# Attention over an image on eight cores: one bound for q, k and v, another order of the work ahead of the first scores

**Profile.** The page is one execution under the profiler, slowest core; times in us unless marked ns, Lnnn a source line. Parts: engine busy times, 40 slices in busy tenths (PEclk is TensorE's granted clock), DMA queues, the critical chain, the costliest instruction groups (busy, mean ns, idle before and its releaser), DMA issues.

```text
span 434.3 us, 10474 instructions; the slowest of 8 cores (432.5 to 434.3 us)
## 1 busy us (share of the span) xinstructions
PE 410.5 (95%) x3324; PEld 268.6 (62%) x3324; DVE 368.6 (85%) x626; ACT 317.0 (73%) x608; POOL 64.9 (15%) x66
## 2 busy tenths in 40 slices
PE   3778898999999999999999999999999999999995
PEld 1444355665666666666666666666666666666664
DVE  4986786998888999899988998899889998976655
ACT  4738657787887677776877687767777777778893
POOL 5555664112310000000100010001000000000000
PEclk9896999999999999999999999999999999999999
DMA  7700100000000020001100020001000200011201
GB/s 189 240 3 9 37 2 2 2 0 2 2 2 2 0 62 15 2 2 37 38 2 2 20 57 0 2 20 57 2 2 0 76 2 2 2 38 39 72 2 38
DMA packets 9314, 11.75 MB, mean 27 GB/s; under 512 B 3340, under 2 KB 4334, under 8 KB 9262
## 3 DMA queue, kind: packets, MB, share of 16 engines
q1 hardware_dynamic: 9074, 10.89, 9.1%
q10 hardware_dynamic: 188, 0.19, 0.2%
HBM read 7.81 MB, written 3.15 MB: 25 GB/s over the span
## 4 chain that ended last, share of the span: by engine, by line
PE 82%; DVE 8%; issue 4%; DMA 2%; ACT 1%; SPq 1%; DVEq 0%; ACTq 0%
PE acc_bank L615 28%; PE s_bank L590 12%; PE s_bank L578 12%; PE m_bank L496 12%; PE s_bank L579 12%; DVE part_max L906 4%; DVE x_part_max L928 2%; DMA x_stage<-x_parts 2%; PE y_bank L663 1%; PE y_bank L665 1%; PE y_bank L664 1%; PE y_bank L651 1%; DVE p_lo L1025 1%; DVE x_lo L952 1%; DMA k_hi<-max_rows 0%
## 5 line engine op out<-in xcount | busy, mean ns | idle before, releaser
L815 ACT ACTIVATE p_hi<-s_bank 128x512 f16<-128x512 f32 x255 | 151.5, 594 | 87.3 <-PE s_bank L590 87.0
L1025 DVE TENSOR_TENSOR p_lo<-s_bank,p_hi 128x512 f16<-128x512 f32 x247 | 169.3, 685 | 36.8 <-ACT s_bank L823 35.4
L906 DVE TENSOR_REDUCE part_max<-m_bank 128x1 f32<-128x512 f32 x256 | 172.9, 680 | 13.6 <-PE m_bank L496 12.7
L823 ACT ACTIVATE s_bank<-s_bank 128x512 f32<-128x512 f32 x247 | 147.4, 597 | 0.0
L615 PE MATMUL acc_bank<-v_ops,p_hi 128*128 128x193 f16 x1024 | 145.7, 246 | 0.0
L615 PE MATMUL acc_bank<-v_ops,p_lo 128*128 128x97 f16 x1024 | 139.9, 207 | 0.2 <-DVE p_lo L1025 0.2
L615 PEld LDWEIGHTS acc_bank<-v_ops,p_lo 128*128 128x128 f16 x1024 | 98.8, 97 | 16.1 <-issue 4.8
L615 PEld LDWEIGHTS acc_bank<-v_ops,p_hi 128*128 128x128 f16 x1024 | 100.0, 98 | 13.0 <-issue 0.7
L496 PE MATMUL m_bank<-q_hi,k_hi 96*128 96x512 f16 x256 | 97.9, 385 | 5.3 <-DVE part_max L906 2.8
L590 PE MATMUL s_bank<-k_hi,q_hi 98*128 98x512 f16 x255 | 97.0, 380 | 1.3 <-DMA k_hi<-max_rows 1.3
L578 PE MATMUL s_bank<-k_lo,q_hi 96*128 96x512 f16 x255 | 96.7, 379 | 0.0
(11 more groups left out here) (161 smaller groups left out, 270.2 us busy)
## 6 DMA issues: line engine op xcount, KB each, us to landing
x_stage<-x_parts SPq DMA_DIRECT2D x16, 256.0 KB, 7.4
y_sb<-x SPq DMA_DIRECT2D x8, 384.0 KB, 3.6
y<-y_sb SPq DMA_DIRECT2D x14, 192.0 KB, 2.1
y<-y_sb SPq DMA_DIRECT2D x4, 96.0 KB, 1.9
k_hi<-max_rows SPq DMA_DIRECT2D x18, 1.0 KB, 2.0
w_in<-w_parts ACTq DMA_DIRECT2D x1, 144.0 KB, 3.0
w_in<-w_parts SPq DMA_DIRECT2D x1, 144.0 KB, 3.1
k_hi<-k_hi SPq DMA_DIRECT2D x1, 96.0 KB, 2.1
```

The lines of the kernel that those rows point to most:

```text
L815: nc.scalar.activation(p_hi[:, g % P_RING, :], s, ACT.Exp, bias=P_SHIFT, scale=exp_scale)
L823: nc.scalar.activation(full, s, ACT.Exp, bias=P_SHIFT, scale=exp_scale).then_inc(p_done, 1)
L906: nc.vector.tensor_reduce(part_max[:, kt, qb:qb + 1], m_bank[number % M_RING][:, :], axis=AX.X, op=ALU.max).then_inc(max_taken, 1)
L1025: nc.vector.tensor_tensor(p_lo[:, g % P_RING, :], s_bank[g % S_RING][:, :], p_hi[:, g % P_RING, :], ALU.subtract).then_inc(p_lo_done, 1)
```

**Starting point.**

| what | value |
|---|---|
| time, median of 3 runs | 436.26 us (436.15 to 436.42) |
| the profiled execution: its own time | 435.96 us |
| its span, slowest core | 434.3 us (cores: 432.5 to 434.3) |
| PE busy | 410.5 us (95%) |
| DVE busy | 368.6 us (85%) |
| ACT busy | 317.0 us (73%) |
| POOL busy | 64.9 us (15%) |
| chain that ended last | PE 82%, DVE 8%, issue 4%, DMA 2%, ACT 1% |
| PE busy tenths, first 8 of 40 slices of 10.9 us | 3 7 7 8 8 9 9 9 |
| PE clock tenths, same slices | 9 8 9 6 9 9 9 9 |

**Reference program.**

```python
# x: (8, 192, 64, 64) f32; Wt: (288, 192), bt: (288,), Wd: (192, 96), bd: (192,)
LATENT = 96
N = H * W                                                    # 4096
t = einsum('bchw,oc->bohw', x, Wt) + bt[None, :, None, None]
Q, V, K = t[:, :96], t[:, 96:192], t[:, 192:]                # each (B, 96, N)
score = einsum('bcq,bck->bqk', Q, K) / sqrt(96)
index = softmax(score, axis=1)                               # over the queries
out = einsum('bcq,bqk->bck', V, index)
out = einsum('bchw,oc->bohw', out, Wd) + bd[None, :, None, None]
return out + x
```

**Patch.** One bound, from the largest weight and the largest bias of all three kinds, takes the place of one each for q, v and k; the factor C goes from separate instructions into a constant of the scales. GpSimd no longer fills the two constant rows of q: it fills a 2x512 tile, and a DMA spreads that over the rows. GpSimd's other fills move ahead of its low halves of x, and its low half of a chunk (from chunk 1 on) waits for VectorE's of the same chunk (chunks 6 and 7 only for that of chunk 5). On VectorE the bounds of the weights come after chunk 0, the low halves of chunks 6 and 7 come after the maximum of x, and the low halves of k0 and q0 come later among the maxima. On TensorE the statistics are turned and spread after v5, tile q1 comes before v3 and q2 before v5, tiles q4 to q7 are made in two parts with a product for the maxima between, and a product for the maxima goes ahead of k1.

```diff
+                    sp.wait_ge(row_const_set, 1)
+                    rows = q_hi[L:LS, :].rearrange("r (j n) -> r j n", n=CHUNK)
+                    sp.dma_start(rows, row_const[:, :].unsqueeze(1).broadcast_to([2, CHUNKS, CHUNK]))\
+                        .then_inc(q_rows_in, 16)
             sp.dma_start(wd_in[:, :], wd).then_inc(wd_landed, 16)
             sp.wait_ge(tile_hi_done, 1)
             sp.dma_start(k_hi[0:L, pass_cols(1)], k_hi[0:L, pass_cols(0)]).then_inc(keys_again, 16)
...
             nc.gpsimd.memset(stats[:, :], 0.0).then_inc(columns_set, 1)
+            nc.gpsimd.memset(row_const[:, :], 2.0 ** ROW_LOG).then_inc(row_const_set, 1)
             pool.wait_ge(columns_set, 2)
+            nc.gpsimd.memset(stats[:, 2:3], LEAST).then_inc(columns_set, 1)
+            pool.wait_ge(columns_set, 3)
             nc.gpsimd.memset(x_lo[R:RB, :, 1, :].bitcast(F32), 1.0).then_inc(x_ones_set, 1)
+            pool.wait_ge(x_ones_set, 1)
+            nc.gpsimd.memset(v_ops[:, :, L:L + 1], 1.0).then_inc(columns_set, 1)
+            pool.wait_ge(columns_set, 4)
+            nc.gpsimd.memset(minus_row[L:LS, :], -2.0 ** ROW_LOG).then_inc(columns_set, 1)
+            pool.wait_ge(columns_set, 5)
+
             for j in range(CHUNKS):
                 pool.wait_ge(x_hi_done, 2 * j + 1)
-                if j == 0:
-                    pool.wait_ge(x_ones_set, 1)
+                if j >= 1:
+                    pool.wait_ge(xb_lo_done, min(j + 1, CHUNKS - 2))
                 nc.gpsimd.tensor_tensor(x_lo[:, j, 0, :], x_stage[:, j, 0, :], x_hi[:, j, 0, :], ALU.subtract)\
                     .then_inc(xa_lo_done, 1)
             pool.wait_ge(xa_lo_done, CHUNKS)
-            nc.gpsimd.memset(v_ops[:, :, L:L + 1], 1.0).then_inc(columns_set, 1)
-            pool.wait_ge(columns_set, 3)
-            nc.gpsimd.memset(q_hi[L:LS, :], 2.0 ** ROW_LOG).then_inc(columns_set, 1)
-            pool.wait_ge(columns_set, 4)
-            nc.gpsimd.memset(minus_row[L:LS, :], -2.0 ** ROW_LOG).then_inc(columns_set, 1)
-            pool.wait_ge(columns_set, 5)
             def copy_lo(u):
...
+                return (m_bank[i % M_RING] if kind == "v" else tile_bank(kind, i))[0:L, :]
+
+            def begin_tile(kind, i):
                 s = slice(KINDS.index(kind) * L, (KINDS.index(kind) + 1) * L)
                 first = (kind, i) == ("v", 0)
+                o = tile_out(kind, i)
...
                 else:
...
+                first = (kind, i) == ("v", 0)
+                o = tile_out(kind, i)
                 if first:
                     pe.wait_ge(w_lo_done, 2)
                 pe.wait_ge(x_hi_done, 2 * i + 2)
@@ -532,13 +554,13 @@
             def turn_stats():
...
                 pe.wait_ge(ident_in, 16)
-                pe.wait_ge(columns_set, 2)
-                pe.wait_ge(stat_done, 5)
+                pe.wait_ge(columns_set, 3)
+                pe.wait_ge(stat_done, 3)
                 nc.tensor.transpose(y_bank[:, 0:P], stats[:, :], ident[:, :]).then_inc(stat_turned, 1)
             def spread_stats():
...
                 pe.wait_ge(scale_step, 2)
-                nc.tensor.matmul(y_bank[:, P:P + 7], ones[:, :], stat_diag[:, :], start=True, stop=True)\
+                nc.tensor.matmul(y_bank[:, P:P + 3], ones[:, :], stat_diag[:, :], start=True, stop=True)\
                     .then_inc(stat_spread, 1)
             def turn_v(i):
...
             make_tile("v", 3)
-            make_tile("q", 1)
             make_tile("v", 4)
+            make_tile("q", 2)
             make_tile("v", 5)
-            make_tile("q", 2)
+            turn_stats()
+            spread_stats()
             make_tile("v", 6)
-            turn_stats()
             make_tile("q", 3)
-            spread_stats()
             make_tile("v", 7)
             max_product(0, 0)
             max_product(0, 1)
             turn_v(0)
             max_product(0, 2)
-            make_tile("q", 4)
+            begin_tile("q", 4)
             max_product(0, 3)
+            end_tile("q", 4)
             max_product(0, 4)
-            make_tile("q", 5)
+            begin_tile("q", 5)
             max_product(0, 5)
+            end_tile("q", 5)
             max_product(0, 6)
             turn_v(1)
             max_product(0, 7)
-            make_tile("q", 6)
+            begin_tile("q", 6)
             max_product(1, 0)
+            end_tile("q", 6)
             max_product(1, 1)
-            make_tile("q", 7)
+            begin_tile("q", 7)
             max_product(1, 2)
+            end_tile("q", 7)
+            max_product(1, 3)
             make_tile("k", 1)
-            max_product(1, 3)
             for g0 in range(0, TILES, 2):
...
-                scale = to_half[:, 1:2]
+                if i == 0:
+                    act.wait_ge(scale_step, V_HALVES_KNOWN)
+                scale = v_to_half[:, :]
                 nc.scalar.activation(v_ops[:, i * KT:(i + 1) * KT, 0:L], src, ACT.Copy, scale=scale)\
                     .then_inc(v_hi_done, 1)
                 if i >= 1:
...
-            for i in range(CHUNKS - 2, CHUNKS):
-                v_to_sbuf(i)
+            v_to_sbuf(CHUNKS - 2)
             act.wait_ge(scale_step, HALVES_KNOWN)
             tile_hi("k", 0)
             tile_hi("q", 0)
+            v_to_sbuf(CHUNKS - 1)
             tile_hi("q", 1)
             tile_hi("q", 2)
             turned_v_hi(0)
...
-
                 dve.wait_ge(wa_landed, 16)
-                w = w_in[:, 0:2, :].rearrange("p i (s l) -> p s i l", s=3)
-                nc.vector.tensor_reduce(w_max[:, :], w, axis=AX.XY, op=ALU.max, apply_absolute_value=True)\
-                    .then_inc(bound_part, 1)
-                b = bias_in[R:RB, :].rearrange("p (s l) -> p s l", s=3)
-                nc.vector.tensor_reduce(b_max[R:RB, :], b, axis=AX.X, op=ALU.max, apply_absolute_value=True)\
-                    .then_inc(bound_part, 1)
-                dve.wait_ge(bound_part, 2)
-                dve.wait_ge(columns_set, 2)
-                for at in range(3):
-                    less = 2.0 ** (QK_TOP_LOG - V_TOP_LOG) if KINDS[at] == "v" else 1.0
-                    nc.vector.tensor_scalar(stats[:, 1 + at:2 + at], w_max[:, at:at + 1], float(C) * less, None,
-                                            ALU.mult).then_inc(bound_part, 1)
-                    last = nc.vector.tensor_scalar(stats[R:RB, 4 + at:5 + at], b_max[R:RB, at:at + 1], LEAST, less,
-                                                   ALU.max, ALU.mult)
-                    last.then_inc(stat_done, 1)
+                dve.wait_ge(columns_set, 3)
+                nc.vector.tensor_reduce(stats[:, 1:2], w_in[:, 0:2, :], axis=AX.XY, op=ALU.max,
+                                        apply_absolute_value=True).then_inc(stat_done, 1)
+                nc.vector.tensor_reduce(stats[R:RB, 2:3], bias_in[R:RB, :], axis=AX.X, op=ALU.max,
+                                        apply_absolute_value=True).then_inc(stat_done, 1)
             def xb_lo(j):
                 dve.wait_ge(x_hi_done, 2 * j + 2)
@@ -953,9 +970,8 @@
                     .then_inc(xb_lo_done, 1)
             def x_all_maximum():
-                dve.wait_ge(bound_part, 5)
                 dve.wait_ge(x_max_done, CHUNKS)
-                nc.vector.tensor_reduce(stats[:, 0:1], x_part_max[:, :], axis=AX.X, op=ALU.max).then_inc(stat_done, 2)
+                nc.vector.tensor_reduce(stats[:, 0:1], x_part_max[:, :], axis=AX.X, op=ALU.max).then_inc(stat_done, 1)
             def find_scales():
...
                     .then_inc(scale_step, 1)
                 dve.wait_ge(stat_spread, 1)
-                nc.vector.tensor_copy(stat_all[:, :], y_bank[:, P:P + 7]).then_inc(scale_step, 1)
+                nc.vector.tensor_copy(stat_all[:, :], y_bank[:, P:P + 3]).then_inc(scale_step, 1)
                 dve.wait_ge(scale_step, 3)
-                nc.vector.scalar_tensor_tensor(bound[:, :], stat_all[:, 1:4], stat_all[:, 0:1], stat_all[:, 4:7],
+                nc.vector.scalar_tensor_tensor(bound[:, :], stat_all[:, 1:2], stat_all[:, 0:1], stat_all[:, 2:3],
                                                ALU.mult, ALU.add).then_inc(scale_step, 1)
                 dve.wait_ge(scale_step, 4)
...
-                nc.vector.tensor_scalar(v_power[:, :], bound[:, 1:2], 2.0 ** -QK_TOP_LOG, None, ALU.mult)\
+                nc.vector.tensor_scalar(v_to_half[:, :], inverse_bound[:, :], 2.0 ** (V_TOP_LOG - C_LOG), None, ALU.mult)\
+                    .then_inc(scale_step, 1)
+                nc.vector.scalar_tensor_tensor(s_scale[:, :], bound[:, :], SCALE * 2.0 ** (2 * C_LOG - 2 * QK_TOP_LOG),
+                                               bound[:, :], ALU.mult, ALU.mult).then_inc(scale_step, 1)
+                nc.vector.tensor_scalar(v_power[:, :], bound[:, :], 2.0 ** (C_LOG - V_TOP_LOG), None, ALU.mult)\
                     .then_inc(scale_step, 1)
             def held_lo(kind, i):
                 u = QK.index((kind, i))
```

(85 more changed lines are left out.)

**Effect.** Slower: a run takes 0.67% more time than it did.

The changed kernel takes 439.14 us (median of 6 runs, 437.85 to 439.90) where the kernel before takes 436.19 us (6 runs, 435.95 to 436.42): ratio 1.0067, 95% interval 1.0051 to 1.0082. That is 2.95 us slower; 432.6 us had been forecast.

The account below looks back on a forecast made before the run. VectorE was taken to set the pace up to the scales, TensorE in the passes behind. Savings of 1.2, 1.0 and 1.5 us made 3.7, with zero behind the scales: 436.26 - 3.7 = 432.6 us, 430.6 to 435.0 us 8 times in 10.

Parts of the forecast that it names:

- Ahead of the scales: 3.7 us less: From the first chunk of x to the scales, three things leave VectorE's path, together 3.7 us.
- The term of 1.2 us: Before the scales: small statistics operations from 14.16 to 15.44 us give way to two reductions, saving about 1.2 us.
- The term of 1.5 us: Before the scales: without GpSimd's fill of q's rows, the 128x7 scaling falls from 1.69 to about 0.2 us.
- The term of 1.0 us: VectorE's low halves of x: ordering GpSimd behind them saves 1.0 and 0.55 us, of which 1.0 counted as lasting.
- Behind the scales: zero, give or take 1.5 us: Stage behind the scales: earlier products for the maxima against later maxima and three moved tiles, priced at zero, give or take 1.5 us.
- seen as 0.75 us: Behind the scales: both low halves of q stand ahead of the next maxima, 0.75 us more there.
- Products come between the parts of q4 to q7, and VectorE takes them earlier: Behind the scales: products for the maxima between tile parts are taken earlier by VectorE; no separate size given.
- Three tiles behind the spreading: v6, q3 and v7 follow the spread of the statistics, in front of the first maxima; no separate size given.
- likely again, only earlier: TensorE still idles before the spread of the statistics, so a slow-clock stretch was likely, only earlier; no separate size given.
- The strongest slower way that the forecast named, 437.1 us: GpSimd's low halves late, v6, q3, v7 at halved clock, q's low halves delaying maxima: 3.7 us eaten, 0.8 us more.
- The passes behind keep their length: Passes behind the first stages: bound by TensorE, unchanged in length, so the end moves by what the start moves.

**Why the prediction was wrong.**

The main cause of the 2.95 us is TensorE's and VectorE's new order just ahead of the first scores: tiles q4 to q7 in parts, a product for the maxima ahead of k1, and the low halves of k0 and q0 later among the maxima. With that late half of the change alone the kernel before became 3.7 us slower (440.26 us); with the other, early half alone (one bound, q's rows by DMA, GpSimd's wait, the statistics behind v5) it took 436.5 us, the time of before. Within it, TensorE's last steps decide: with VectorE's order as before, putting back tile q7 whole and k1 ahead of the twelfth product brought 439.24 us down to 436.32 us. Neither q7 whole alone (439.54 us) nor VectorE's order alone (439.24 us) did that; which of the rest, k1's place or the sum of them, is needed was not separated.

The forecast was 432.6 us, by 3.7 us less ahead of the scales and nothing, give or take 1.5 us, behind them.

- **Ahead of the scales: 3.7 us less.** The spreading of the statistics starts 3.18 us earlier on average over the cores, near the forecast, but two of the forecast's three terms were mis-sized, and that the sum came near is luck. The term of 1.2 us for the small operations on the bounds holds: 1.28 us of them are gone. The term of 1.5 us was for the scaling, which took 1.69 us and ended as GpSimd's fill of q's rows ended. That was so on core 0 alone; on the seven others the scaling took 0.23 us before as after, and from the turning to the spreading of the statistics 1.67 us pass before and 1.95 after. The term of 1.0 us, for low halves of x held beside GpSimd, was core 0's too: there those of chunks 2 to 5 took 4.71 us together and take 3.7 now, but as the mean of the eight cores they took 3.67 us before and 3.70 after. They had taken 0.67 or about 1.2 us in turn; now each takes 0.92, as the next one begins while GpSimd is at work. What stood in no term made up for it: the low half of chunk 6 went behind the maximum of x, which gives 1.12 us, and most of another 1.1 us comes from the two remaining reductions, which moved in part into a time in which VectorE had waited for a chunk of x. GpSimd's wait alone wasn't tried.
- **Behind the scales: zero, give or take 1.5 us.** This is the step that failed. From the spreading to the first scores the mean over the cores went from 17.35 to 21.85 us, 4.5 us more. The spreading gained 3.18 us, and 0.62 us more pass behind the first scores: -3.18 + 4.50 + 0.62 = +1.94 us, the change of the mean span. The slowest core, which the metric takes, lost 2.9 us.
- **The largest part of the loss was seen as 0.75 us.** The forecast counted the second low half of q that stands ahead of the next maxima, but not what TensorE does meanwhile. It stands 2.9 us, on all eight cores, ahead of its eleventh product for the maxima, whose bank VectorE frees late. Before, it stood 0.83 us there with q7 made and only k1 and a product to come. Now three fifths of q7, a further product and k1 come behind it, and they run, for the most part, at the halved clock: 3.88 us to the first scores instead of 1.69. "Products come between the parts of q4 to q7, and VectorE takes them earlier" was true up to q6 only. In q7 the cut in two parts puts products whose inputs are ready behind a wait that isn't theirs. The rest of the 4.5 us is 0.83 us more from the spreading to the first product and 1.48 us more from there to the eleventh.
- **The split of the maxima took longer as well,** 1.51 us for 4 elements a partition, against 0.79 us: VectorE's operation ended as the second of two GpSimd operations ended (42.69 + 0.89 = 43.58; 42.09 + 1.51 = 43.60). The Trainium skill, "SBUF — State Buffer", section "SBUF: two separate sides", says that the port pair which the two engines share is an exclusive lock, held for a whole instruction. This trace agrees in that VectorE waited until GpSimd's operation ended, and here it waited for two in a row; so does the scaling on core 0 before the change, which ended with the fill. The longer split alone isn't what cost the time: with VectorE's order and TensorE's last steps as before it still took 1.52 us, and the kernel took 436.32 us.
- **Three tiles behind the spreading, a slow stretch "likely again, only earlier".** Named, and priced at nothing. In the kernel before, tile q3 stood between the turning and the spreading, and on seven of the eight cores TensorE didn't wait there; the change took it out, so TensorE now stands 1.6 us and makes three tiles behind. That costs most of what the front had gained: with the early half of the change alone the spreading was 2.65 us earlier, the first scores only 0.49. Making v6 in the 1.66 us in which TensorE stood ahead of the spreading brought 436.5 us down to 433.06 us, in a kernel without the late half. So a gain of the forecast's size exists, but not in the order in which the change issues the tiles.
- **The strongest slower way that the forecast named, 437.1 us,** had two of the right parts, the three tiles at the halved clock and the late low halves of q. It lacked the 2.9 us in which TensorE stands with work left behind it, and put GpSimd's lateness first, while TensorE waits 0.42 us at most for GpSimd's low halves in the changed kernel's trace.
- **The passes behind keep their length.** Nearly: 387.6 us from the first scores to the end, against 387.0. With the early half of the change alone it is 387.5. Its cause wasn't tried.

The clock makes the stand dearer. These are windows rows (length; busy PE, PEld, DVE, ACT, POOL; clock; DMA) of the slowest core, first of the changed kernel, then of the one with VectorE's order and TensorE's last steps as before, in which TensorE stands 1.56 us:

```profile
43.00:46.00 3.00, 0.10 (x2) 0.06 (x1) 2.89 (x6) 0.71 (x2) 1.73 (x2) 0.95 0.05 1
46.00:49.00 3.00, 3.00 (x8) 1.76 (x9) 1.72 (x3) 1.06 (x2) 0.00 (x0) 0.50 0.40 131
```

```profile
43.00:46.00 3.00, 1.44 (x7) 0.73 (x6) 2.89 (x5) 2.33 (x4) 2.48 (x4) 1.00 0.03 0
46.00:49.00 3.00, 2.51 (x12) 1.20 (x12) 2.02 (x4) 1.64 (x4) 1.01 (x2) 1.00 0.48 134
```

TensorE worked 0.10 us in the first stretch and then made 8 matmuls in 3 us at 0.50, which is 1.2 of 2.4 GHz; in the other kernel 12 at full clock, in less time. The price shows where the work is the same: with tile q7 whole in the changed kernel, every core stood about 2.2 us, and the seven products from the eleventh for the maxima to the first scores then took 2.04 us on two cores and 3.12 us on the six others. The Trainium skill, "TensorE: Matmul & The Clock Gate", section "What's actually happening", says that the throttled state is the default and that activity releases it. The rows agree: TensorE ran at 0.50 behind the 2.9 us in which it stood, and behind that work, at 49.75 us, a product took 0.39 us again. In front of the first products the rows tell less: all cores of the changed kernel stand alike ahead of the spreading, yet six then show a lower clock and two, cores 5 and 6, stay at 1.00 (from 26 to 34 us). Why they differ is open.

**What to carry to other kernels.**

When an engine's instructions are interleaved more finely, look at what stands behind each one that can wait: ready work belongs ahead of a wait for a bank, not behind it. A stage that becomes shorter gives nothing if the engine that sets the end must still make the same tiles behind it; move tiles into the time in which it stands, as v6 here. Read a held operation on every core before it goes into a sum: the 1.69 us of one core were 0.23 on seven. And price a stand twice, for its length and for the clock at which the work behind it runs.

**What was not expected of the hardware.**

The clock of TensorE differs between cores that run the same program at the same time. With the early half of the change alone the spreading starts at 26.70 and 26.62 us on cores 1 and 6; from 26 to 34 us their clocks are 0.58 and 1.00, and their spans end 3.4 us apart. With eight cores and a metric that takes the slowest, a gain on most cores can go unseen: over its runs this kernel's mean core ends 0.7 us earlier than that of the kernel before, its slowest core less than 0.1 us. From one execution to the next it varies as well: in the kernel before, the cores of one execution differed by as little as 1.1 us and by as much as 4.1 us.
